# A graph convolution's epilogue on two tiles at a time: one transpose, one block-diagonal product and one split for each pair

## The chip, the cores and the metric

The kernel runs on one core of a Trainium2 chip. Times are device microseconds of that core from launch to end; the time of a kernel is the median of several executions. One further execution was run under the hardware profiler, and all rows below come from it.

## The reference

The model passes 3125 nodes of 256 features through two graph layers and two expert layers. The part that matters here is the static branch of the first graph layer: three graph convolutions in a row, each with its own 64 x 64 weights, on the first 64 features. dinv is the inverse root of a node's degree.

```
x_static = x[:, :64]
for i in range(3):
    hw  = x_static @ W_static[i]
    msg = hw[row] * (dinv[row] * dinv[col])[:, None]
    x_static = relu(segment_sum(msg, col) + b_static[i])
```

## The kernel before

The 3125 nodes are 25 tiles of 125 (T = 25, P = 125), and C0 is 64. An earlier stage has turned the 50000 edges into a matrix of counts, 25 x 25 blocks of 125 x 125 in bf16, kept on the chip (`counts_of`). A convolution is then a product of the counts with the messages. To keep f32 accuracy with bf16 operands, each tile's messages are split into three bf16 parts (`split3`), which stand side by side as 192 columns.

The kernel is written by hand in stages. Each engine runs its own list of instructions in program order, they wait for each other by semaphores, and a barrier of all engines ends each stage. `static_messages` prepares the first messages. Then `static_sums` is called twice (i = 0 and 1): it sums the messages of layer i, and makes the messages of layer i + 1 from the sums. `last_sums` does the sums of the last layer. The functions called between them, `add_high_counts`, do nothing in this run but read a register.

In static_sums before, every tile d goes through the same steps:

- TensorE, `aggregate` (L1109): 25 matmuls of bf16 blocks, with 192 columns, into the PSUM bank p_agg.
- VectorE, `update` (L1166, L1169, L1175): adds the three parts, scales by dinv and adds the own term, and takes the relu, into h_now.
- TensorE, `turn` (L1125): transposes h_now of the tile (125 x 64 in f32) into p_turn_s.
- ScalarE, `take_turned` (L1150): copies it into hT_s.
- TensorE, `multiply` (L1118): hT_s times the next layer's 64 x 64 weights, g.w_static, into p_mul_s. An f32 product shows as two matmul rows in the trace, one for each pass.
- ScalarE, `scale` (L1143): scales by dinv into scaled_s.
- VectorE, `split` (L721 to L725 by split3, then L1188): five steps that wait for each other give the three bf16 parts, and a sixth computes the own term (own) of the next layer.

The steps are staggered over a loop d (`over_tiles`): at step d TensorE aggregates tile d, multiplies tile d - 2 and turns tile d - 1, in this order; VectorE updates tile d and splits tile d - 3. All buffers between the engines are double.

In the second call GpSimd also clears an array of 3.2 MB in HBM (`clear_rows`, L1054 and L1060). SP, which issues the DMAs of most stages, has no work in static_sums. The weights of all three layers come in static_messages, in the middle of a queue of other loads.

Of the kernel before, what the change touches and what calls it, by code (L numbers as in the profile page):

```python
# [6 lines left out]
F32 = mybir.dt.float32  # L7
# [4 lines left out]
ALU = mybir.AluOpType  # L12
ACT = mybir.ActivationFunctionType
# [3 lines left out]
P = 125  # L17
# [3 lines left out]
C0 = 64  # L21
# [957 lines left out]
def static_messages(nc, g):  # L979
# [4 lines left out]
    with stage(nc) as (ctx, sem):  # L984
# [11 lines left out]
        with nc.Block() as block:  # L996
            @block.sync
            def _(sp):
                move(sp, scaled, g.both[:, 0], product_in)
                sp.dma_start(g.b_static[:], g.L0_gnn_b_static[None, :, :].to_broadcast([P, 3, C0])).then_inc(rest_in, 16)  # L1000
                sp.dma_start(g.w_static[:], g.L0_gnn_W_static.rearrange("k i o -> i k o")).then_inc(rest_in, 16)
                sp.dma_start(g.b2[:], g.L0_gnn_b2[None, :].to_broadcast([P, C0])).then_inc(rest_in, 16)
                move(sp, g.h, g.both[:, 1], rest_in)
                sp.wait_ge(rest_in, 80)
# [16 lines left out]
            def _(dve):  # L1021
# [23 lines left out]
                dve.wait_ge(rest_in, 80)  # L1045
# [22 lines left out]
def static_sums(nc, g, i):  # L1068


    now, after = g.parts[i % 2], g.parts[(i + 1) % 2]
    with stage(nc) as (ctx, sem):
        sb = lambda n, s, d: ctx.enter_context(nc.sbuf_tensor(unique(n), s, d))
        ps = lambda n: [ctx.enter_context(nc.psum_tensor(unique(f"{n}{b}"), [128, 512], F32)) for b in range(2)]
        summed, h_now = sb("summed", [P, 2, 2, C0], F32), sb("h_now", [P, 2, C0], F32)
        hT, scaled, left = sb("hT_s", [C0, 2, P], F32), sb("scaled_s", [P, 2, C0], F32), sb("left_s", [P, C0], F32)
# [7 lines left out]
        SPLIT = 6  # L1084
        row = lambda a, t: a[:, bass.ds(t, 1), :].rearrange("p a c -> p (a c)")

        def over_tiles(body):


            for d in range(T + 3):  # L1090
                body(d, d % 2)
# [4 lines left out]
        with nc.Block() as block:  # L1096
            @block.gpsimd
            def _(pool):
                if i == 1:
                    clear_rows(nc, pool, zero, g.results.rearrange("n d -> (n d)"), cleared, clear_out)  # L1100

            @block.tensor
            def _(pe):
# [33 lines left out]
            @block.scalar  # L1137
            def _(act):
                def scale(n, b):
                    act.wait_ge(multiplied, n + 1)  # L1140
                    if again(n):
                        act.wait_ge(split_step, (n - 1) * SPLIT)
                    nc.scalar.activation(scaled[:, b, :], p_mul[b][0:P, 0:C0], ACT.Copy,  # L1143
                                         scale=g.dinv_s[:, bass.ds(n, 1)]).then_inc(scaled_ready, 1)

                def take_turned(n, b):
                    act.wait_ge(h_turned, n + 1)
                    if again(n):
                        act.wait_ge(multiplied, n - 1)
                    nc.scalar.copy(hT[:, b, :], p_turn[b][0:C0, 0:P]).then_inc(turn_read, 1)  # L1150

                def body(d, b):
                    if within(d - 2):
                        scale(d - 2, b)
                    if within(d - 1):
                        take_turned(d - 1, 1 - b)

                over_tiles(body)

            @block.vector  # L1160
            def _(dve):
                V = nc.vector

                def update(d, b):
# [8 lines left out]
                    if again(d):  # L1173
                        dve.wait_ge(h_turned, d - 1)
                    V.tensor_scalar_max(h_now[:, b, :], summed[:, b, 1, :], 0.0).then_inc(h_ready, 1)  # L1175

                def split(n, b):

                    whole, c = scaled[:, b, :], [0]

                    def step(ins):
                        c[0] += 1
                        ins.then_inc(split_step, 1)
                        dve.wait_ge(split_step, n * SPLIT + c[0])

                    dve.wait_ge(scaled_ready, n + 1)
                    split3(nc, step, whole, lambda k: after[:, n, k, :], left[:])
                    V.scalar_tensor_tensor(out=g.own[:, n, :], in0=whole, scalar=g.dinv_s[:, n:n + 1],  # L1188
                                           in1=g.b_static[:, i + 1, :], op0=ALU.mult, op1=ALU.add).then_inc(split_step, 1)

                def body(d, b):
                    if within(d):
                        update(d, b)
                    if within(d - 3):
                        split(d - 3, 1 - b)
# [1567 lines left out]
def program(nc, g):  # L2763
# [9 lines left out]
    with ExitStack() as whole:  # L2773
# [10 lines left out]
        with ExitStack() as graph:  # L2784
# [17 lines left out]
            g.w_static, g.b_static = keep(graph, "w_static", [C0, 3, C0], F32), keep(graph, "b_static", [P, 3, C0], F32)  # L2802
# [57 lines left out]
```

## Time and profile before

| what | value |
|---|---|
| three executions, median (lowest to highest) | 2031.44 us (2030.98 to 2035.49) |
| profiled execution, its own time | 2032.29 us |
| span of that execution in the trace | 2030.6 us |
| TensorE, VectorE, ScalarE busy, share of the span | 84%, 47%, 25% |
| first call of static_sums: first aggregating matmul, last addition of the split | 472.61 us, 546.53 us |
| second call of static_sums: the same | 548.61 us, 622.09 us |

The time of an execution is a little longer than the span, which counts from the first to the last instruction in the trace. The two calls of static_sums take 74 us each of the 2031. Positions in the trace are microseconds from the span's start.

### The profile page before, as it was taken

The page shows a single profiled execution, that of the slowest core. Times are in us where ns is not written, and L with a number is a line of the kernel's source. Part 1 is how long each engine was busy: PE and PEld are TensorE (multiplying, and loading weights), DVE is VectorE, ACT ScalarE, POOL GpSimd, SP SyncE. Part 2 cuts the span into 40 slices and gives each one's busy share as a digit, 9 for nine tenths or more (in the row PEclk, how much of TensorE's full clock was granted, in tenths as well). Part 3 has the DMA queues.
Part 4 walks back from the last instruction along what each step waited for, and adds up shares of the span by engine and source line. Part 5 has one row for each costly group of instructions (what it writes and reads, how often), then busy time and mean ns, then how long its engine had stood idle before and what let it go on. Part 6 is the DMA issues. An engine that isn't in the chain of part 4 may idle for free. (4 is left out here: it accounts for less than half of the span.)

```text
span 2030.6 us, 31139 instructions
## 1 busy us (share of the span) xinstructions
PE 1711.1 (84%) x10397; PEld 1185.9 (58%) x10397; DVE 946.0 (47%) x2151; ACT 514.2 (25%) x1213; POOL 347.5 (17%) x441
## 2 busy tenths in 40 slices
PE   3889999966898758999679999999999743999990
PEld 2668999966898625666434445555444322656660
DVE  7988899966675642544450001010100375333334
ACT  3437888862110121112120000000000120222220
POOL 0002333320000004232200000000000001555550
PEclk8899999987898878999889999999999866999995
DMA  4113444440015143336265534435655070222217
GB/s 83 39 54 118 138 139 139 138 135 7 16 51 129 38 134 93 108 95 165 55 158 147 154 93 111 116 107 143 179 147 154 4 241 24 53 55 59 57 46 190
DMA packets 118816, 208.71 MB, mean 103 GB/s; under 512 B 31795, under 2 KB 94796, under 8 KB 118325
## 3 DMA queue, kind: packets, MB, share of 16 engines
q1 hardware_dynamic: 90123, 178.33, 31.5%
q0 software_dynamic: 25056, 23.92, 4.5%
q10 hardware_dynamic: 3524, 5.00, 0.7%
q8 instruction: 65, 1.06, 0.2%
q14 instruction: 48, 0.39, 0.1%
HBM read 141.34 MB, written 68.19 MB: 103 GB/s over the span
## 5 line engine op out<-in xcount | busy, mean ns | idle before, releaser
L2162 PE MATMUL bank_w<-strips_w,room_w 125*128 125x500 f32 (+1 forms) x700 | 266.8, 542 | 29.9 <-DVE room_w L2209 27.9
L2162 PE MATMUL bank_w<-strips_w,later_w 125*128 125x500 f32 (+1 forms) x700 | 264.1, 538 | 3.1 <-DVE aggT_w L2216 1.6
L2162 PEld LDWEIGHTS bank_w<-strips_w,room_w 125*128 125x128 f32 x700 | 127.3, 192 | 171.6 <-issue 142.8
L2162 PEld LDWEIGHTS bank_w<-strips_w,later_w 125*128 125x128 f32 x700 | 126.0, 190 | 141.6 <-issue 139.7
L826 DVE TENSOR_TENSOR hot_b<-hot_b,marks 125x1512 bf16<-125x1512 bf16 (+1 forms) x175 | 150.9, 862 | 23.1 <-DVE hot_b L819 0.5
L920 PE MATMUL p_cw<-hot_b 125*125 125x252 bf16 x625 | 151.6, 278 | 5.9 <-ACT h L875 1.2
L855 POOL COPY degs_now<-marks 125x16 bf16 (+3 forms) x175 | 92.9, 531 | 339.6 <-PE p_cw L923 189.0
L923 PE MATMUL p_cw<-hot_b 125*125 125x126 bf16 x1250 | 150.4, 220 | 0.0
L923 PEld LDWEIGHTS p_cw<-hot_b 125*125 125x125 bf16 x1250 | 145.1, 138 | 0.0
L2651 ACT ACTIVATE hidT_v<-p_h_v,b_v 128x125 f32<-128x125 f32 x232 | 65.7, 366 | 190.0 <-PE p_h_v L2610 190.0
L1912 PE MATMUL p_out_f<-w_first,hid_f 128*125 128x256 f32 x512 | 112.6, 381 | 0.8 <-ACT hid_f L1929 0.8
L1901 PE MATMUL p_hid_f<-xT_f,w_first 128*128 128x500 f32 x256 | 111.6, 595 | 0.9 <-DVE xT_f L1945 0.9
L2621 PE MATMUL p_y_v<-w_all,hidT_v 128*125 x464 | 109.9, 379 | 1.8 <-ACT hidT_v L2651 1.8
L2599 PE MATMUL p_up_v<-w_all,xT_v 128*125 x232 | 110.8, 600 | 0.7 <-DVE xT_v L2664 0.6
L819 DVE TENSOR_TENSOR hot_b<-marks,iota 125x1008 bf16<-125x1008 bf16 (+1 forms) x175 | 109.3, 625 | 2.7 <-PE p_cw L923 1.7
L2059 POOL TENSOR_TENSOR strips_w<-strips_w,ident 125x125 f32<-125x125 f32 x50 | 21.5, 433 | 490.8 <-DMA strips_w<-weights_dram 484.8
L1912 PEld LDWEIGHTS p_out_f<-w_first,hid_f 128*125 128x125 f32 x512 | 95.4, 188 | 16.5 <-ACT hid_f L1929 1.6
L875 ACT COPY h<-p_cw 125x500 f32<-125x500 f32 (+1 forms) x175 | 93.9, 536 | 15.8 <-DMA weights_dram<-h 14.9
L867 ACT CAST countT<-p_t 125x504 bf16<-125x504 f32 (+1 forms) x175 | 96.1, 549 | 6.2 <-PE p_t L911 6.2
L911 PE MATMUL p_t<-hot_b 125*125 125x126 bf16 x625 | 96.7, 249 | 0.0
L920 PEld LDWEIGHTS p_cw<-hot_b 125*125 125x125 bf16 x625 | 86.4, 138 | 11.4 <-issue 6.4
L2566 POOL DMA_INDIRECT results_dram<-y_v,out_at x58 | 71.2, 1228 | 109.5 <-DVE y_v L2671 109.5
(433 smaller groups left out, 2685.2 us busy)
## 6 DMA issues: line engine op xcount, KB each, us to landing
strips_w<-weights_dram SPq DMA_DIRECT2D x50, 875.0 KB
strips_w<-weights_dram SPq DMA_DIRECT2D x50, 492.2 KB
weights_dram<-h SPq DMA_DIRECT2D x100, 218.8 KB
w_first<-in_L_ffn_w_dram SPq DMA_DIRECT2D x16, 1024.0 KB
weights_dram<-h SPq DMA_DIRECT2D x75, 164.1 KB
w_all<-in_L_ffn_W_dram SPq DMA_DIRECT2D x16, 512.0 KB
y_u<-results_dram SPq DMA_DIRECT2D x10, 560.0 KB
strips_w<-weights_dram SPq DMA_DIRECT2D x50, 101.6 KB
```

Source lines behind the costliest of these rows:

```text
L819: V.tensor_tensor(hot[:, r, 0:2 * k * C].rearrange("p (q h z) -> p q h z", q=2 * k, z=2), ids[:, :, None, :].to_broadcast(two), g.iota[:P, ...
L826: V.tensor_tensor(hot[:, r, 2 * k * C:5 * k * C].rearrange("p (a u h z) -> p a u h z", a=3, u=k, z=2), hot[:, r, k * C:2 * k * C].rearrang ...
L867: nc.scalar.copy(turned[:, r, 0:k, :].rearrange("p u e -> p (u e)"), p_t[r][:P, 0:k * C]).then_inc(ev_t, 1)
L875: nc.scalar.copy(strip[:, r, 0:k, :], p_cw[r][:, 0:k, C:C + P]).then_inc(ev_w, 1)
L911: mm = nc.tensor.matmul(p_t[r][:P, u * C:(u + 1) * C], now[:, 1, u, 0:P], now[:, 0, u, :], start=True, stop=True)
L920: nc.tensor.matmul(p_cw[r][:, u, 0:2 * C], source, now[:, 1:3, u, :], start=True, stop=False, skip_group_check=True)
L923: mm = nc.tensor.matmul(p_cw[r][:, u, C:2 * C], source, now[:, f, u, :], start=False, stop=f == 4, skip_group_check=True)
L1901: mm = nc.tensor.matmul(p_hid[n % 3][:, 0:CP], w1[:, k, f, m * 128:(m + 1) * 128], xT[:, k, f, :], start=(f == 0), stop=(f == F - 1))
L1912: mm = nc.tensor.matmul(p_out[n % 2][0:P, 0:D], hid[:, k, m, u * P:(u + 1) * P], w2[:, k, m, :], start=(m == 0), stop=(m == M1 - 1))
L2162: mm = nc.tensor.matmul(bank[2 * c + f][:, 0:k * P], rows[:, s, f * 128:(f + 1) * 128], strips[:, n % RING, lo:lo + k * P], start=(s == 0) ...
L2599: mm = nc.tensor.matmul(p_up[b][0:P, :], xT[:, b, f, :], g.w1_all[:, bass.ds(e, 1), f, :].rearrange("p a o -> p (a o)"), start=(f == 0), s ...
L2621: mm = nc.tensor.matmul(p_y[b][0:P, 0:D], hidT[:, b, m, :], w, start=(m == 0), stop=(m == M2 - 1))
```

## The change

Turn, product and split now take two tiles at once. Tiles 2j and 2j + 1 are a pair j; there are 13, the last with one tile. The relu of the two tiles goes side by side into one h_now of 128 columns. One transpose makes of it a hT_s with 128 rows: the first tile's 64 features, and below them the second's. It is multiplied by w_two, a 128 x 128 matrix that holds the 64 x 64 weights twice along its diagonal and zeros elsewhere, so the 128 columns of the result are the two tiles' results side by side. ScalarE scales each half with its own tile's dinv. VectorE splits both halves in one, with the own terms of the two tiles behind.

At step d TensorE aggregates tile d. At an even d it then turns pair d/2 - 1, at an odd d it multiplies pair (d - 3)/2. VectorE updates tile d, and at an even d splits pair d/2 - 2. The loop has one step more.

The matrix w_two belongs to the stage: GpSimd clears it first thing, SP waits for that and loads the two blocks, and TensorE waits for the loads ahead of the first product. The load of g.w_static in static_messages is gone.

```diff
@@ static_messages, SP
-                sp.dma_start(g.w_static[:], g.L0_gnn_W_static.rearrange("k i o -> i k o")).then_inc(rest_in, 16)
@@ static_sums
-        summed, h_now = sb("summed", [P, 2, 2, C0], F32), sb("h_now", [P, 2, C0], F32)
-        hT, scaled, left = sb("hT_s", [C0, 2, P], F32), sb("scaled_s", [P, 2, C0], F32), sb("left_s", [P, C0], F32)
+        summed, h_now = sb("summed", [P, 2, 2, C0], F32), sb("h_now", [P, 2, 2, C0], F32)
+        hT, scaled, left = sb("hT_s", [2 * C0, 2, P], F32), sb("scaled_s", [P, 2, 2, C0], F32), sb("left_s", [P, 2, C0], F32)
+        w_two = sb("w_two_s", [2 * C0, 2 * C0], F32)
-        SPLIT = 6
+        SPLIT, NJ = 7, (T + 1) // 2
+        tiles = lambda j: range(2 * j, min(2 * j + 2, T))
+        size = lambda j: C0 * len(tiles(j))
+            @block.sync
+            def _(sp):
+                sp.wait_ge(w_empty, 1)
+                for k in range(2):
+                    half = slice(C0 * k, C0 * (k + 1))
+                    sp.dma_start(w_two[half, half], g.L0_gnn_W_static[i + 1]).then_inc(w_in, 16)
             @block.gpsimd
             def _(pool):
+                pool.memset(w_two[:], 0.0).then_inc(w_empty, 1)
@@ TensorE
-                def multiply(n, b):
-                    pe.wait_ge(turn_read, n + 1)
-                    if again(n):
-                        pe.wait_ge(scaled_ready, n - 1)
-                    nc.tensor.matmul(p_mul[b][0:P, 0:C0], hT[:, b, :], g.w_static[:, i + 1, :], start=True,
+                def multiply(j):
+                    b = j % 2
+                    pe.wait_ge(turn_read, j + 1)
+                    if j == 0:
+                        pe.wait_ge(w_in, 32)
+                    if j >= 2:
+                        pe.wait_ge(scaled_ready, 2 * (j - 1))
+                    nc.tensor.matmul(p_mul[b][0:P, 0:size(j)], hT[0:size(j), b, :], w_two[0:size(j), 0:size(j)], start=True,
                                      stop=True).then_inc(multiplied, 1)
-                def turn(n, b):
-                    pe.wait_ge(h_ready, n + 1)
-                    if again(n):
-                        pe.wait_ge(turn_read, n - 1)
-                    nc.tensor.transpose(p_turn[b][0:C0, 0:P], h_now[:, b, :], g.ident[0:P, 0:P]).then_inc(h_turned, 1)
+                def turn(j):
+                    b = j % 2
+                    pe.wait_ge(h_ready, tiles(j)[-1] + 1)
+                    if j >= 2:
+                        pe.wait_ge(turn_read, j - 1)
+                    nc.tensor.transpose(p_turn[b][0:size(j), 0:P],
+                                        h_now[:, b].rearrange("p u c -> p (u c)")[:, 0:size(j)],
+                                        g.ident[0:P, 0:P]).then_inc(h_turned, 1)
                 def body(d, b):
                     if within(d):
                         aggregate(d, b)
-                    if within(d - 2):
-                        multiply(d - 2, b)
-                    if within(d - 1):
-                        turn(d - 1, 1 - b)
+                    if d % 2 and 0 <= d // 2 - 1 < NJ:
+                        multiply(d // 2 - 1)
+                    if d % 2 == 0 and 0 <= d // 2 - 1 < NJ:
+                        turn(d // 2 - 1)
@@ ScalarE, scale
+                    for u, n in enumerate(tiles(j)):
+                        nc.scalar.activation(scaled[:, b, u, :], p_mul[b][0:P, u * C0:(u + 1) * C0], ACT.Copy,
+                                             scale=g.dinv_s[:, n:n + 1]).then_inc(scaled_ready, 1)
@@ VectorE, split
+                    dve.wait_ge(scaled_ready, last)
+                    split3(nc, step, whole, lambda k: after[:, first:last, k, :], left[:, 0:last - first, :])
+                    for u, n in enumerate(tiles(j)):
+                        V.scalar_tensor_tensor(out=g.own[:, n, :], in0=whole[:, u, :], scalar=g.dinv_s[:, n:n + 1],
+                                               in1=g.b_static[:, i + 1, :], op0=ALU.mult, op1=ALU.add).then_inc(split_step, 1)
```

TensorE's list of the first call of static_sums before, from its start: p_agg_1 is the aggregate (xr and counts are two places where counts are kept), p_turn_s_1 the turn, p_mul_s_1 the product; behind the names stand the partitions and columns of the result.

```order
L1109 MATMUL p_agg_1<-xparts,xr 125x192 x50
L1125 MATMUL p_turn_s_1<-ident,h_now 64x125
L1109 MATMUL p_agg_1<-xparts,xr 125x192 x25
L1118 MATMUL p_mul_s_1<-w_static,hT_s 125x64
L1125 MATMUL p_turn_s_1<-ident,h_now 64x125
L1109 MATMUL p_agg_1<-xparts,xr 125x192 x25
```

The same place on TensorE after the change, with the same names:

```order
L1122 MATMUL p_agg_1<-xparts,xr 125x192 x75
L1142 MATMUL p_turn_s_1<-ident,h_now 128x125
L1122 MATMUL p_agg_1<-xparts,xr 125x192 x25
L1134 MATMUL p_mul_s_1<-w_two_s,hT_s 125x128
L1122 MATMUL p_agg_1<-xparts,counts 125x192 x25
```

The first turn has moved behind the third aggregate and the first product behind the fourth. A product and a turn no longer stand next to each other: each has an aggregate of 25 on both sides.

VectorE's list of one tile in the middle of the first call before, the update of one tile and the split of an earlier one:

```order
L1166 TENSOR_REDUCE summed<-p_agg_1 125x64
L1169 SCALAR_TENSOR_TENSOR summed<-summed,dinv_s,own 125x64
L1175 TENSOR_SCALAR h_now<-summed 125x64
L721 CAST parts<-scaled_s 125x64
L722 TENSOR_TENSOR left_s<-scaled_s,parts 125x64
L723 CAST parts<-left_s 125x64
L724 TENSOR_TENSOR left_s<-left_s,parts 125x64
L725 CAST parts<-left_s 125x64
L1188 SCALAR_TENSOR_TENSOR own<-scaled_s,dinv_s,b_static 125x64
```

The same place on VectorE after the change, from the end of one split through the odd and the next even tile's updates to the end of the next split:

```order
L1211 SCALAR_TENSOR_TENSOR own<-scaled_s,dinv_s,b_static 125x64 x2
L1188 TENSOR_REDUCE summed<-p_agg_1 125x64
L1191 SCALAR_TENSOR_TENSOR summed<-summed,dinv_s,own 125x64
L1197 TENSOR_SCALAR h_now<-summed 125x64
L1188 TENSOR_REDUCE summed<-p_agg_1 125x64
L1191 SCALAR_TENSOR_TENSOR summed<-summed,dinv_s,own 125x64
L1197 TENSOR_SCALAR h_now<-summed 125x64
L721 CAST parts<-scaled_s 125x2x64
L722 TENSOR_TENSOR left_s<-scaled_s,parts 125x128
L723 CAST parts<-left_s 125x2x64
L724 TENSOR_TENSOR left_s<-left_s,parts 125x128
L725 CAST parts<-left_s 125x2x64
```

The odd tile's update now stands behind a whole split of two tiles, and two updates stand between one split and the next.

## Rows read from the trace of the kernel before

**Rows 1.** Busy time of each engine by stretches, with the granted clock.

```profile
core 0: us, PE busy (x) PEld busy (x) DVE busy (x) ACT busy (x) POOL busy (x), PEclk, DMA share, GB/s
482.00:541.00 59.00, 58.86 (x620) 54.50 (x619) 44.76 (x194) 11.09 (x46) 0.00 (x0) 1.00 0.01 2
...
548.60:556.00 7.40, 7.39 (x59) 7.39 (x60) 1.33 (x5) 0.26 (x1) 2.76 (x2) 0.65 0.25 58
```

**Rows 2.** Who waited for whom, both calls: us in total, times, longest.

```profile
ACT scaled_s L1143 <- PE p_mul_s L1118: 99.2, 46, 2.2
...
PE p_mul_s L1118 <- ACT hT_s L1150: 3.4, 4, 1.4
```

**Rows 3.** Timeline of TensorE, one tile: start, duration, instruction, shapes, count.

```profile
505.80 0.43 PE L1118 MATMUL p_mul_s<-w_static,hT_s 64*125 64x64 f32 x2
506.15 0.29 PE L1125 MATMUL p_turn_s<-ident,h_now 125*64 125x125 f32 x1
506.29 2.23 PE L1109 MATMUL p_agg<-xparts,counts 125*125 125x192 bf16 x25
508.44 0.43 PE L1118 MATMUL p_mul_s<-w_static,hT_s 64*125 64x64 f32 x2
```

**Rows 4.** Timeline of TensorE, the aggregates of tiles 2 and 24, first call.

```profile
479.81 2.23 PE L1109 MATMUL p_agg<-xparts,xr 125*125 125x192 bf16 x25
...
538.04 2.23 PE L1109 MATMUL p_agg<-xparts,counts 125*125 125x192 bf16 x25
```

**Rows 5.** Timeline of TensorE, the second call's first turn, without a product.

```profile
554.69 0.74 PE L1109 MATMUL p_agg<-parts,xr 125*125 125x192 bf16 x7
555.26 0.27 PE L1125 MATMUL p_turn_s<-ident,h_now 125*64 125x125 f32 x1
555.37 0.25 PE L1109 MATMUL p_agg<-parts,xr 125*125 125x192 bf16 x1
```

**Rows 6.** Timeline of TensorE in last_sums: two turns, two products, an aggregate.

```profile
658.52 0.38 PE L1260 MATMUL p_turn_l<-ident,h 125*64 125x125 f32 x2
659.14 1.13 PE L1266 MATMUL p_out_l<-wa_l,hT_l 65*125 65x256 f32 x4 [0.24 <-ACT hT_l L1298]
660.11 0.25 PE L1281 MATMUL p_agg_l<-xparts,counts 125*125 125x192 bf16 x1
```

**Rows 7.** The product of last_sums by its line: duration in ns, min/median/max.

```profile
L1266 PE MATMUL p_out_l<-wa_l,hT_l x50: 379/379/482, 651.8 to 699.4; 65*125 65x256 f32 x50
```

**Rows 8.** Timeline of TensorE in the first stage: a product of 128 rows.

```profile
76.47 0.33 PE L299 MATMUL bank_a<-w_a,hid_a 128*125 128x64 f32 x2
76.64 0.28 PE L326 MATMUL bank_a<-value_a,place_a 125*125 125x125 bf16 x2
```

**Rows 9.** Timeline of VectorE behind the first call's last aggregate, four splits.

```profile
540.31 0.36 DVE L1166 TENSOR_REDUCE summed<-p_agg 125x64 f32<-125x192 f32 x1 [0.34 <-PE p_agg L1109]
...
541.13 0.18 DVE L721 CAST parts<-scaled_s 125x64 bf16<-125x64 f32 x1
...
542.33 0.28 DVE L1188 SCALAR_TENSOR_TENSOR own<-scaled_s,dinv_s,b_static 125x64 f32<-125x64 f32 x1
542.53 0.19 DVE L721 CAST parts<-scaled_s 125x64 bf16<-125x64 f32 x1
...
546.53 0.28 DVE L1188 SCALAR_TENSOR_TENSOR own<-scaled_s,dinv_s,b_static 125x64 f32<-125x64 f32 x1
```

**Rows 10.** Two subtractions on VectorE by their lines, 64 and 320 columns.

```profile
L724 DVE TENSOR_TENSOR left_s<-left_s,parts x25: 224/225/226, 486.3 to 546.0; 125x64 f32<-125x64 f32 x25
...
L1037 DVE TENSOR_TENSOR scaled<-scaled,xparts x10: 491/492/493, 457.2 to 468.4; 125x320 f32<-125x320 f32 x10
```

**Rows 11.** GpSimd's work in the second call, and a stretch behind it.

```profile
548.37 1.17 POOL L1054 MEMSET zero_s<- 125x1280 f32 x1 [110.39 <-POOLq L63]
549.86 1.82 POOL L1060 DMA_DIRECT2D results_dram<-zero_s  x1 [0.32 <-POOL zero_s L1054]
...
556.00:576.00 20.00, 20.00 (x216) 18.64 (x214) 13.54 (x59) 3.40 (x14) 0.00 (x0) 1.00 0.32 131
```

More of the change, by code:

```diff
@@ L1000, in _ @@
                 sp.dma_start(g.b_static[:], g.L0_gnn_b_static[None, :, :].to_broadcast([P, 3, C0])).then_inc(rest_in, 16)
-                sp.dma_start(g.w_static[:], g.L0_gnn_W_static.rearrange("k i o -> i k o")).then_inc(rest_in, 16)
                 sp.dma_start(g.b2[:], g.L0_gnn_b2[None, :].to_broadcast([P, C0])).then_inc(rest_in, 16)
                 move(sp, g.h, g.both[:, 1], rest_in)
-                sp.wait_ge(rest_in, 80)
+                sp.wait_ge(rest_in, 64)
             @block.scalar
@@ L1044, in _ @@
                         subtract(m, k)
-                dve.wait_ge(rest_in, 80)
+                dve.wait_ge(rest_in, 64)
                 dve.wait_ge(own_done, NM)
@@ L1083, in static_sums @@
         weighted = sem("weighted_s")
-        SPLIT = 6
+        SPLIT, NJ = 7, (T + 1) // 2
+        tiles = lambda j: range(2 * j, min(2 * j + 2, T))
+        size = lambda j: C0 * len(tiles(j))
         row = lambda a, t: a[:, bass.ds(t, 1), :].rearrange("p a c -> p (a c)")
         def over_tiles(body):
-            for d in range(T + 3):
+            for d in range(T + 4):
                 body(d, d % 2)
@@ L1138, in _, with scale, take_turned @@
             def _(act):
[L1139 to L1150, printed above, removed]
+                def scale(j):
+                    b = j % 2
+                    act.wait_ge(multiplied, j + 1)
+                    if j >= 2:
+                        act.wait_ge(split_step, (j - 1) * SPLIT)
+                    for u, n in enumerate(tiles(j)):
+                        nc.scalar.activation(scaled[:, b, u, :], p_mul[b][0:P, u * C0:(u + 1) * C0], ACT.Copy,
+                                             scale=g.dinv_s[:, n:n + 1]).then_inc(scaled_ready, 1)
+                def take_turned(j):
+                    b = j % 2
+                    act.wait_ge(h_turned, j + 1)
+                    if j >= 2:
+                        act.wait_ge(multiplied, j - 1)
+                    nc.scalar.copy(hT[0:size(j), b, :], p_turn[b][0:size(j), 0:P]).then_inc(turn_read, 1)
                 def body(d, b):
[L1153 to L1156, printed above, removed]
+                    if d % 2 and 0 <= d // 2 - 1 < NJ:
+                        scale(d // 2 - 1)
+                    if d % 2 == 0 and 0 <= d // 2 - 1 < NJ:
+                        take_turned(d // 2 - 1)
                 over_tiles(body)
@@ L1172, in update, with split @@
                     dve.wait_ge(before_relu, d + 1)
[L1173 to L1179, printed above, removed]
+                    if d >= 4 and d % 2 == 0:
+                        dve.wait_ge(h_turned, d // 2 - 1)
+                    V.tensor_scalar_max(h_now[:, d // 2 % 2, d % 2, :], summed[:, b, 1, :], 0.0).then_inc(h_ready, 1)
+                def split(j):
+                    first, last = tiles(j)[0], tiles(j)[-1] + 1
+                    whole, c = scaled[:, j % 2, 0:last - first, :], [0]
                     def step(ins):
@@ L1183, in step @@
                         ins.then_inc(split_step, 1)
[L1184 to L1189, printed above, removed]
+                        dve.wait_ge(split_step, j * SPLIT + c[0])
+                    dve.wait_ge(scaled_ready, last)
[3 more added lines that the diff above has]
+                                               in1=g.b_static[:, i + 1, :], op0=ALU.mult, op1=ALU.add).then_inc(split_step, 1)
                 def body(d, b):
@@ L1193, in body @@
                         update(d, b)
-                    if within(d - 3):
-                        split(d - 3, 1 - b)
+                    if d % 2 == 0 and 0 <= d // 2 - 2 < NJ:
+                        split(d // 2 - 2)
                 if i == 0:
@@ L2801, in program @@
             g.parts, g.own = (g.xparts, keep(graph, "parts", [P, T, 3, C0], BF16)), keep(graph, "own", [P, T, C0], F32)
-            g.w_static, g.b_static = keep(graph, "w_static", [C0, 3, C0], F32), keep(graph, "b_static", [P, 3, C0], F32)
+            g.b_static = keep(graph, "b_static", [P, 3, C0], F32)
             g.dinv_s, g.b2 = keep(graph, "dinv_s", [P, T], F32), keep(graph, "b2", [P, C0], F32)
```

1 line of the change is left out of this document (added).

## The prediction

> **What bounds the kernel now.** The page's averages over the span say nothing of the stage that changes, so I cut the first call of static_sums out by a stretch. From 482 to 541 us TensorE works 58.86 of 59.00 us at a granted clock of 1.00, the 2.4 GHz level, while VectorE works 44.76 [rows 1]. The list of waits agrees: ScalarE stood 99.2 us for the products, TensorE only four times and 3.4 us in all for ScalarE [rows 2]. So the order of TensorE's own instructions sets the pace, and a tile's worth of time saved there shortens the stage, until VectorE is the slower one or the tail behind the last aggregate begins, which is VectorE's.
>
> **One tile now.** TensorE's instructions of one tile [rows 3]: 25 aggregating matmuls in 2.23 us, of which the last one is 0.25, so they start every 1.98/24 = 0.0825 us. The product begins 0.17 us after the last of them has started, the turn 0.35 us after the product, the next aggregate 0.14 us after the turn. From product to product a tile takes 508.44 - 505.80 = 2.64 us. Over the whole steady part the aggregate of tile 2 starts at 479.81 and that of tile 24 at 538.04 [rows 4]: 58.23 us for 22 tiles, 2.647 each. Its 25 aggregating matmuls alone would be 25 x 0.0825 = 2.063; product and turn add 0.584.
>
> **What a turn costs alone.** At the start of the second call a turn stands between two aggregates without a product: the aggregate's last matmul starts at 555.18 (554.69 + 0.74 - 0.25), the turn 0.08 later, the next aggregate 0.11 after it [rows 5]. A turn alone adds 0.11. So the product of 64 columns adds 0.584 - 0.11 = 0.47.
>
> **Why the product is so dear.** It runs as two passes with weights of 64 rows and 125 columns. In last_sums the product hT x wa is of the same kind with 65 rows and 256 columns: four passes take 659.14 to 660.11, 0.97 us with 0.10 us of exposed weight load ahead of the first, so 0.217 a pass and 0.109 for 128 columns; the aggregate behind it starts with no gap left over [rows 6]. That 0.10 is also the difference of 482 and 379 ns, the longest and the usual pass [rows 7]. In the first stage a product of 128 rows and only 64 columns stands ahead of bf16 matmuls: two passes in 0.17 us [rows 8], against 0.35 for the 64-row product here. I read from this that the 64-row product pays about 0.09 us on entering (0.17 against 0.08) and the rest on leaving, and that a product of 65 or 128 rows does not. The Trainium skill, "TensorEngine Tiling (Array Packing)", section Key Properties, says that changing the tiling mode drains the engine, and counts a contraction of 64 as a mode of its own; the rows agree, and by that rule the drain goes and the product is priced as below. The skill's "TensorE: Matmul & The Clock Gate", section LDWEIGHTS, speaks against it: the load's time depends on the columns, not on the contraction; if that were all, the 64 rows would not be what costs, and the sum would be that of the first rival.
>
> **The change on TensorE, per pair of tiles.**
> - Removed: one turn and one product of two.
> - The remaining turn has weights of 128 columns instead of 64 and still moves 125 columns: 0.11. No row has it behind an aggregate with its semaphore long up. A load of f32 weights of 125 columns takes 0.10 [rows 7], and the aggregating matmul over it covers 0.08: I add 0.02. Bounds: 0 (fully covered) and 0.10 (not at all).
> - The remaining product has 128 rows and moves 128 columns: 2 x 0.109 = 0.218 from [rows 6], and the same 0.02 for its first load. Upper bound: that of the first rival.
> - A pair therefore costs 50 x 0.0825 + 0.13 + 0.238 = 4.49 us instead of 5.29.
>
> From the first matmul of tile 2 to that of tile 24 there are now 22 aggregates, 11 turns and 11 products: 45.38 + 11 x 0.368 = 49.42 against 58.23, **8.8 us less a call**. The turn of tile 0, which stood ahead of tile 2's aggregate, is gone as well: 0.1.
>
> **VectorE.** Updating a tile (reduce, add, relu) takes 541.13 - 540.31 = 0.82, splitting one 542.53 - 541.13 = 1.40 [rows 9]. One split of two tiles has the same five steps at 128 columns and two additions of 0.20 spacing. A subtraction takes 225 ns at 64 columns and 492 at 320 [rows 10]: 1.04 ns a column, 0.07 for 64 more. Five such steps add 0.33 and the second addition 0.20: 1.93. The casts may grow less; with no growth at all it is 1.60. A pair then needs 2 x 0.82 + 1.93 = 3.57 of 4.49 us. The order matters: behind the even tile's aggregate stand its update, a split of two tiles and only then the odd tile's update, for which the next turn waits. That is done 0.1 + 0.82 + 1.93 + 0.82 = 3.67 us after the even aggregate; the turn is due two aggregates, a turn and a product later, 4.4 us after it. So 0.75 us is spare.
>
> **The tail.** After the last aggregate VectorE now does one update and four splits, from 540.31 to 546.53 + 0.28, 6.50 us. It will do one update, two splits of two and one of one: 0.82 + 2 x 1.93 + 1.48 = 6.16, the last split with the full 0.28 of its last addition. Tile 24's product waits for the split before last to free its buffer, and is scaled while the last split of two runs. Gain 0.3 a call.
>
> **Covered at no cost.** The doubled matrix is cleared by GpSimd and loaded by two issues on SP, idle in this stage. In the second call these stand ahead of clear_rows: its memset of 1280 columns takes 1.17 us and its transfer of 3.2 MB (3125 rows of 1 KB) is issued at 549.86 [rows 11], while the two loads of 16 KB wait only for a memset of 128 columns, so they are issued ahead of it or beside it. The first product is due two aggregates and a turn after 555.26 [rows 5], near 559.5. ScalarE scales twice per pair as before. The load of w_static that left static_messages was behind the transfers that VectorE waits for.
>
> **Sum.** 2 x (8.8 + 0.1 + 0.3) = 18.4 us. The profiled execution took 2032.29 us (span 2030.6), so 2013.9; the three runs have a median of 2031.44, 0.85 lower, so **2013.0 us**. Alone, this case spans 2010 to 2017: both weight loads fully exposed add 2 x 22 x 0.08 = 3.5, fully covered take off 0.9, the casts 0.5. Each stage begins at the lower level of the clock (1.2 GHz): a mean of 0.65 over the second call's first 7.40 us [rows 1] is 5.2 us of it. I take 0.8 us more or less of that at each restart, half of it lost work, over the few stages that follow: 1.5 either way.
>
> **The rivals.**
> 1. *The product keeps its price.* If the gap is not of the 64 rows, a pair's product costs 0.47 + 2 x 0.054 = 0.58 and not 0.238: 11 x 0.34 x 2 = 7.5 us given up, 2020.5 us. Against it stand [rows 6, 8]; for it, that no row has exactly this neighbourhood.
> 2. *The doubled matrix comes late in the second call.* The transfer of clear_rows shares the engines until about 577: 58 GB/s over the 7.40 us to 556 are 0.43 MB [rows 1], and the other 2.8 of 3.2 MB need 21 us at 131 GB/s [rows 11]. If the loads landed only behind it, the first product would wait from 559.5, 17.5 us: 2030.5, no measurable change. Against it: they are issued first.
> 3. *VectorE becomes the bound, and the kernel is slower.* The place is the turn's wait for the odd tile's relu. With a split of two above 1.93 + 0.75 = 2.7 us TensorE begins to wait, and a pair then takes 1.64 us and the split. Pairs and tails together lose all of the gain at a split of 3.4 us (11 pairs and a tail with two such splits). At 4.0, near three times a single split, as if writes in two runs of 64 columns were slow: 22 x (5.64 - 5.29) + 2 x (2.30 + 8.00 - 6.50) = 15.3 us longer, 2046.7. Against it: the slope with width [rows 10].
>
> **Chances.** Main case 0.75, rival 1 0.14, rival 2 0.03, rival 3 with a wait of which only part of the gain is left 0.03, rival 3 beyond the break-even 0.03, anything else 0.02. A difference under 0.2% (4 us) can hardly be told from none. Faster 0.94, same 0.03, slower 0.03. The range reaches up to rival 1: 2010 to 2021.
>
> **What the next profile would show.** In the steady part a product row of 128 columns that starts 0.08 to 0.11 after the last aggregate matmul, and the next aggregate 0.22 after it; tile 2 to tile 24 in 49.4 us; no idle time before a turn; a split of two of 1.6 to 1.93 us; the two loads landed before 553. The prediction is wrong if the product's row still begins 0.17 after the aggregate (rival 1), if TensorE's idle time ends on VectorE's relu (rival 3), or if one long idle stands ahead of the first product of the second call (rival 2).

## The result, and the profile after

The changed kernel took 2008.9 us (median of 4 runs, 2007.9 to 2012.26) against 2031.29 for the kernel before beside it: ratio 0.9891, interval 0.9876 to 0.9906. Timed again on two chips it came to 0.9898 (0.9882 to 0.9914) and 0.9894 (0.9874 to 0.9914). It is faster, by 20.6 to 22.4 us in the three comparisons, where 18.4 were forecast; 2008.9 lies 1.1 us below the forecast range. The profiled execution took 2008.43 us, its span 2006.3.

Busy time by stretches, answering to [rows 1]: the first call from 482 us to its last aggregates, and the start of the second.

```profile
core 0: us, PE busy (x) PEld busy (x) DVE busy (x) ACT busy (x) POOL busy (x), PEclk, DMA share, GB/s
482.00:530.00 48.00, 48.00 (x569) 47.85 (x567) 33.20 (x134) 8.34 (x32) 0.00 (x0) 1.00 0.01 2
538.06:545.46 7.40, 7.40 (x72) 7.40 (x73) 1.68 (x6) 0.00 (x0) 2.89 (x2) 0.79 0.26 59
```

TensorE is still never idle while the tiles run, and VectorE's share fell from 76 to 69%. The waits of both calls (answering to [rows 2]) say the same: ScalarE waits for the products, TensorE for almost nothing.

```profile
ACT scaled_s L1164 <- PE p_mul_s L1134: 46.1, 24, 2.0
...
PE p_mul_s L1134 <- ACT hT_s L1172: 1.4, 4, 0.4
```

TensorE's timeline of one pair, answering to [rows 3], and the first and the last turn of two tiles in the call, which stand behind the aggregates of tiles 2 and 24, answering to [rows 4]:

```profile
480.53 0.27 PE L1142 MATMUL p_turn_s<-ident,h_now 125*128 125x125 f32 x1
...
489.48 0.27 PE L1142 MATMUL p_turn_s<-ident,h_now 125*128 125x125 f32 x1
489.59 2.23 PE L1122 MATMUL p_agg<-xparts,counts 125*125 125x192 bf16 x25
491.65 0.41 PE L1134 MATMUL p_mul_s<-w_two_s,hT_s 128*125 128x128 f32 x2
491.90 2.23 PE L1122 MATMUL p_agg<-xparts,counts 125*125 125x192 bf16 x25
493.96 0.27 PE L1142 MATMUL p_turn_s<-ident,h_now 125*128 125x125 f32 x1
...
529.79 0.27 PE L1142 MATMUL p_turn_s<-ident,h_now 125*128 125x125 f32 x1
```

From turn to turn a pair takes 493.96 - 489.48 = 4.48 us, where it took 5.29 [rows 4]. The aggregate's last matmul starts at 489.59 + 2.23 - 0.25 = 491.57, the product 0.08 later, the next aggregate 0.25 after the product. From the first of these turns to the last there are 49.26 us. Like the 58.23 of [rows 4] they hold 22 aggregates with their turns and products.

VectorE between the two turns and behind the call's last aggregate, answering to [rows 9]:

```profile
490.51 0.22 DVE L721 CAST parts<-scaled_s 125x128 bf16<-125x128 f32 x1
...
491.94 0.48 DVE L1211 SCALAR_TENSOR_TENSOR own<-scaled_s,dinv_s,b_static 125x64 f32<-125x64 f32 x2
492.33 0.35 DVE L1188 TENSOR_REDUCE summed<-p_agg 125x64 f32<-125x192 f32 x1
...
493.04 0.20 DVE L1197 TENSOR_SCALAR h_now<-summed 125x64 f32<-125x64 f32 x1
...
529.99 0.36 DVE L1188 TENSOR_REDUCE summed<-p_agg 125x64 f32<-125x192 f32 x1 [0.93 <-PE p_agg L1122]
...
535.67 0.28 DVE L1211 SCALAR_TENSOR_TENSOR own<-scaled_s,dinv_s,b_static 125x64 f32<-125x64 f32 x1
```

A split of two takes 492.33 - 490.51 = 1.82 us. The odd tile's relu ends at 493.24, and the turn that needs it starts at 493.96: 0.72 us spare. From the last aggregate's reduce to the last own there are 5.96 us, where 6.50 stood.

The second call's doubled matrix, answering to [rows 5, 11] (GpSimd, then TensorE):

```profile
537.82 0.20 POOL L1111 MEMSET w_two_s<- 128x128 f32 x1 [65.42 <-POOLq L63]
537.96 1.17 POOL L1053 MEMSET zero_s<- 125x1280 f32 x1
539.45 1.82 POOL L1059 DMA_DIRECT2D results_dram<-zero_s  x1 [0.32 <-POOL zero_s L1053]
...
545.88 2.23 PE L1122 MATMUL p_agg<-parts,xr 125*125 125x192 bf16 x25
547.95 0.41 PE L1134 MATMUL p_mul_s<-w_two_s,hT_s 128*125 128x128 f32 x2
```

Its first product stands where TensorE's order puts it, 0.07 us after the aggregate's last matmul: the matrix was there.

**Where the time came from.** The kernel before and the changed one were each profiled three times, in pairs. The mean span fell by 21.7 us (2030.6, 2027.4, 2024.5 to 2006.3, 2006.2, 2005.0). Of this the two calls, from the first aggregating matmul to the last own, give 9.75 and 9.97 (74.19, 73.52, 73.66 to 63.52, 64.47, 64.12 in the first). The rest is not of the stage: +0.6 in last_sums, +2.0 behind it, less 0.5 ahead of the first call and 0.2 in the gap between the calls. What of the 2.0 belongs to the change was not tested: that part of the span took 1333.5, 1333.8 and 1329.3 us before and 1331.2, 1330.2 and 1329.2 after, so the pairs differ by 2.3, 3.6 and 0.2, and the kernel before by over 4 from itself.

What a call lost to the clock is read at its start. These are the first 8 us of the first call, of the second and of last_sums: the kernel before, in the first pair (the execution of [rows 1]) and in the third.

```profile
472.62:480.62 8.00, 8.00 (x61) 8.00 (x62) 5.13 (x8) 0.26 (x1) 0.00 (x0) 0.62 0.01 3
548.61:556.61 8.00, 8.00 (x66) 8.00 (x67) 1.67 (x6) 0.26 (x1) 2.75 (x2) 0.68 0.26 61
624.18:632.18 8.00, 8.00 (x70) 8.00 (x71) 1.73 (x6) 0.00 (x0) 0.07 (x1) 0.71 0.31 92
```

```profile
471.60:479.60 8.00, 8.00 (x68) 8.00 (x69) 5.32 (x8) 0.26 (x1) 0.00 (x0) 0.69 0.01 3
547.08:555.08 8.00, 8.00 (x70) 8.00 (x71) 1.68 (x6) 0.26 (x1) 2.74 (x2) 0.72 0.26 63
622.46:630.46 8.00, 8.00 (x72) 8.00 (x73) 1.73 (x6) 0.00 (x0) 0.00 (x0) 0.74 0.31 92
```

The same for the changed kernel, in the first pair and in the third:

```profile
472.44:480.44 8.00, 8.00 (x74) 8.00 (x75) 5.33 (x8) 0.00 (x0) 0.00 (x0) 0.76 0.03 7
538.06:546.06 8.00, 8.00 (x79) 8.00 (x80) 1.76 (x7) 0.00 (x0) 2.89 (x2) 0.81 0.26 63
603.15:611.15 8.00, 8.00 (x80) 8.00 (x81) 1.93 (x7) 0.00 (x0) 0.07 (x1) 0.82 0.37 98
```

```profile
472.03:480.03 8.00, 8.00 (x67) 8.00 (x68) 5.33 (x8) 0.00 (x0) 0.00 (x0) 0.68 0.03 7
538.11:546.11 8.00, 8.00 (x74) 8.00 (x75) 1.68 (x6) 0.00 (x0) 2.77 (x2) 0.76 0.28 66
603.58:611.58 8.00, 8.00 (x78) 8.00 (x79) 1.73 (x6) 0.00 (x0) 0.07 (x1) 0.80 0.36 96
```

TensorE is busy throughout in all twelve; only the granted clock differs, and with it the matmuls that fit in. The work lost in 8 us is 8 x (1 - clock): 3.04, 2.56 and 2.32, in all 7.9 us, in the first profile of before, and 1.92, 1.52 and 1.44, in all 4.9, in the first of after. So 3.0 us come from here in this first pair, whose spans differ by 24.3. In the third pair it is 6.8 against 6.1. With the second pair (6.6 and 6.8) the means are 7.1 and 5.9: 1.2 us. Taking each call's own loss off its length, a call gained 9.46 to 9.62 us in all three pairs, 9.54 in the mean: **19.1 us** is what the change saves in the stage.

### The profile page after: what moved, and what is told of

Same layout as the page of the kernel before. It is cut to its first block and busy times, and to the rows that moved or that the text cites. A ratio compares the mean times of both kernels' runs of the same rounds, so it can differ in the third digit from the quotient of the medians.

```text
span 2006.3 us, 30738 instructions
## 1 busy us (share of the span) xinstructions
PE 1687.4 (84%) x10325; PEld 1173.3 (58%) x10325; DVE 925.3 (46%) x2031; ACT 509.5 (25%) x1189; POOL 348.2 (17%) x443
```

## The experiments

My theory: the price is that of the 64 rows between instructions of 125 rows on TensorE, some 0.3 us a tile, and the pairing saves a part of its own besides. First rival: the rows don't matter, and the pairing alone saves. For the size of the whole: the surplus over the sum is the clock at the restarts, against a hidden gain of the change. Each ratio is to the kernel before, run beside it.

| kernel | us | ratio (95%) | a pair, steady part | tails, us |
|---|---|---|---|---|
| before, profiled a second time | 2029.11 | | 5.294 | 6.55, 6.54 |
| before, profiled a third time | 2026.19 | | 5.294 | 6.55, 6.55 |
| changed, second timing | 2008.52 | 0.9898 (0.9882 to 0.9914) | 4.478 | 6.00, 6.12 |
| changed, third timing | 2007.11 | 0.9894 (0.9874 to 0.9914) | 4.478 | 6.00, 6.12 |
| 65 rows in before | 2014.69 | 0.9930 (0.9913 to 0.9947) | 4.726 | 6.55 |
| pairs with 64 rows | 2020.43 | 0.9973 (0.9962 to 0.9984) | 5.058 | 5.99, 6.12 |
| changed, tiles split singly | 2012.65 | 0.9932 (0.9919 to 0.9945) | 4.478 | 7.95, 7.96 |
| changed, earlier split | 2009.91 | 0.9899 (0.9883 to 0.9915) | 4.478 | 4.85 |
| before, dummies | 2020.10 | 0.9969 (0.9958 to 0.9980) | 5.294 | 6.56 |
| changed, dummies | 2000.73 | 0.9873 (0.9858 to 0.9887) | 4.478 | 6.00, 6.12 |
| both: dummies, earlier split | 1999.06 | 0.9863 (0.9841 to 0.9886) | 4.478 | 4.93, 4.92 |
| the same, fewer dummies | 2001.72 | 0.9880 (0.9861 to 0.9898) | 4.478 | 4.92, 4.92 |

The pair is the time from the instruction behind tile 2's aggregate to the one behind tile 24's, in the first call, over 11; the tail runs from the last aggregate's end to the last own's.

**Both kernels once more.**

> The kernel before, unchanged, in another profiled execution. In the first profile the lower clock level (0.5) lasted 6.1, 5.2 and 4.7 us after the first aggregating matmul of the two static_sums calls and of last_sums; after the change 3.9, 3.0 and 2.9, which is worth 3.1 us of the gain. Theory A (where the rise falls is scatter of the execution): this look shows other values than 6.1, 5.2, 4.7, anywhere between 2.8 and 6.2, and the span moves by up to half the difference. Theory B (the change causes it): 6.1, 5.2 and 4.7 again within 0.3.

> The changed kernel, unchanged, timed in five rounds. Theory A (clock restarts are scatter): about 18.4 us of the sum plus 0.3 of the tail, a ratio near 0.991 (2012 to 2013 us); the lower level lasts anything between 2.8 and 6.2 us at the three starts. Theory B (the change causes them): ratio 0.989 (2009), 3.9, 3.0 and 2.9 us again.

The steady parts came out at 58.23 and 49.26 us again to the second decimal. What moved between executions was the clock at the starts and the parts of the span ahead of and behind the three stages.

**Before, with one more row.** One zero row under hT_s and under w_static makes the product 65 rows and leaves its result as it is.

```
-        hT = sb("hT_s", [C0, 2, P], F32)
+        hT = sb("hT_s", [C0 + 1, 2, P], F32)
...
+                pool.memset(g.w_static[C0:C0 + 1, :, :], 0.0)
...
+                pool.memset(hT[C0:C0 + 1, :, :], 0.0)
```

> The kernel before, tile by tile, with one row of zeros added to the weights and to hT, so that the product has 65 rows and not 64; the result is the same. Theory (the 64 rows cost, by a drain on entering and leaving): product and turn add 0.107 + 0.13 + 0.03 to an aggregate instead of 0.584, the tile takes about 2.33 us instead of 2.647, at which VectorE (2.31 us a tile) is just as long; 22 x 0.315 x 2 = 13.9 us less, about 2017.5, ratio 0.9931, without pairing anything. Rival (the product costs 0.47 whatever its rows): 2.65 us a tile and no change, 2031.

TensorE's timeline of one tile in it:

```profile
491.54 2.22 PE L1114 MATMUL p_agg<-xparts,counts 125*125 125x192 bf16 x25
493.60 0.35 PE L1125 MATMUL p_mul_s<-w_static,hT_s 65*125 65x64 f32 x2
493.80 0.27 PE L1132 MATMUL p_turn_s<-ident,h_now 125*64 125x125 f32 x1
493.91 2.22 PE L1114 MATMUL p_agg<-xparts,counts 125*125 125x192 bf16 x25
```

Against [rows 3] the product starts 0.08 instead of 0.17 after the aggregate's last matmul, the turn 0.20 instead of 0.35 after the product, the aggregate 0.11 instead of 0.14 after the turn. A tile takes 2.363 us for 2.647: 0.284 less for a row of zeros, 6.25 us a call in the steady part. The two passes of the product have moved together too: their line lasts 0.35 us for 0.43, so some 0.08 of the 0.284 was lost between them. The first rival falls. The gain (ratio 0.9930) is about two thirds of the change's.

**The pairs, with 64 rows.** The changed kernel with its order and buffers, but two turns of 64 columns and two products of 64 rows at each place.

```
-                    nc.tensor.matmul(p_mul[b][0:P, 0:size(j)], hT[0:size(j), b, :], w_two[0:size(j), 0:size(j)], ...)
+                    for u, n in enumerate(tiles(j)):
+                        mm = nc.tensor.matmul(p_mul[b][0:P, u * C0:(u + 1) * C0], hT[:, b, u, :], w_two[0:C0, 0:C0], ...)
...
```

> The changed kernel with the doubled matrix undone: both tiles of a pair are turned and multiplied in the changed kernel's steps, but each with its own turn of 64 columns and its own product of 64 rows, two turns together and two products together; ScalarE copies both turned tiles in one, the split stays paired. Theory (the 64 rows cost by a drain on entering and on leaving, now paid once a pair, and each pass still waits for its load): 4.125 + 2 x 0.107 + 0.80 = 5.14 us a pair, that is 2 x 11 x 0.15 + 1.2 = 4.5 us less than before, 2026. Rival (the gain is from the order of the steps, a turn and a product a whole aggregate apart): close to the changed kernel, 2012.

Its timeline on TensorE:

```profile
487.36 0.65 PE L1135 MATMUL p_mul_s<-w_two_s,hT_s 64*125 64x64 f32 x4
487.93 2.28 PE L1122 MATMUL p_agg<-xparts,counts 125*125 125x192 bf16 x25
490.05 0.38 PE L1145 MATMUL p_turn_s<-ident,h_now 125*64 125x125 f32 x2
490.26 2.23 PE L1122 MATMUL p_agg<-xparts,counts 125*125 125x192 bf16 x25
```

From the product to the next aggregate 0.57 us pass for four passes of 64 columns, where the changed kernel takes 0.25 for two of 128. A pair costs 5.058 (5.14 was expected), so 0.58 more than the changed kernel's. That is close to 2 x 0.284 = 0.57, but not the same price found twice: the second turn is in it (0.21 us to the next aggregate here, 0.11 in the changed kernel), and two passes more, while the 64 rows are entered and left once a pair and not twice. So the price of the rows is read from the 65-row kernel alone. From there the change splits in two: of the 0.82 a pair that it saves, 0.57 belongs to the rows, and 0.25 (4.726 - 4.478) to doing two tiles in one. Setting two tiles side by side with their 64 rows kept saves 0.24 (5.294 - 5.058), so the order of the steps is not the whole gain.

**The changed kernel, splitting each tile by itself.** VectorE goes back to five steps at 64 columns per tile; the rest stays.

```
-                    if d % 2 == 0 and 0 <= d // 2 - 2 < NJ:
-                        split(d // 2 - 2)
+                    if within(d - 4):
+                        split(d - 4)
```

> The changed kernel with one part undone: VectorE splits tile by tile, one tile a step, tile d - 4 at step d; turn and product stay paired. Theory: VectorE then needs 0.82 + 1.40 + 0.1 = 2.32 us a tile against TensorE's 2.24, so it becomes the bound: 4.64 a pair instead of 4.48, 22 x 0.16 = 3.6 us, and a tail of four splits or more, 0.5 to 2 us a call: 2013 to 2016. Rival (TensorE's part is the whole gain and the paired split only tidies up): the same time as the changed kernel within 1 us.

I expected VectorE to become the bound; that was wrong. Its timeline shows why:

```profile
488.83 0.36 DVE L1188 TENSOR_REDUCE summed<-p_agg 125x64 f32<-125x192 f32 x1
...
491.05 0.35 DVE L1188 TENSOR_REDUCE summed<-p_agg 125x64 f32<-125x192 f32 x1
...
493.31 0.36 DVE L1188 TENSOR_REDUCE summed<-p_agg 125x64 f32<-125x192 f32 x1
```

An update and a split take 491.05 - 488.83 = 2.22 us, so two of each 4.44, and a pair 4.48: VectorE just keeps up, TensorE's pair is unchanged. The joint split is worth nothing in the steady part. The tail is 1.95 us longer here in the first call and 1.84 in the second, 3.8 us in all; part of that is the order of this edit, by which five single splits are left behind the last aggregate, where the kernel before had four. The ratio lies 0.0038 above the changed kernel's (7.7 us); the profiled execution of this kernel was its fastest (2007.57 of up to 2015.33), so what lengthened the others isn't seen.

**The changed kernel, splitting one step earlier.**

```
-                    if d % 2 == 0 and 0 <= d // 2 - 2 < NJ:
-                        split(d // 2 - 2)
+                    if d % 2 and 0 <= d // 2 - 1 < NJ:
+                        split(d // 2 - 1)
```

> The changed kernel with the split of a pair one step earlier, right after the odd tile's update in the step of its product, where the scaled product is ready 0.1 us after VectorE is. Theory (TensorE is the bound of the steady part, VectorE of the tail): the pair stays at 4.48 us, and behind the last aggregate stand one split of two less the part already done, so the tail is 4.8 us instead of 6.0: 1.2 us less per call, 2.4 in all, ratio to the kernel before 0.9878 if that of the changed kernel is 0.989. Rival (VectorE's order is already what paces the pair): the pair changes by more than 0.05 us, and the time moves by more than 2.2 us beyond the tail.

The tails did become 1.15 and 1.3 us shorter, and the time didn't fall. The first 8 us of the three starts:

```profile
471.91:479.91 8.00, 8.00 (x63) 8.00 (x64) 5.25 (x8) 0.00 (x0) 0.00 (x0) 0.64 0.03 7
537.05:545.05 8.00, 8.00 (x65) 8.00 (x66) 1.67 (x6) 0.00 (x0) 2.89 (x2) 0.66 0.26 62
602.04:610.04 8.00, 8.00 (x66) 8.00 (x67) 1.73 (x6) 0.00 (x0) 0.07 (x1) 0.66 0.30 91
```

They lose 8.3 us, 2.4 more than the mean of 5.9 of the changed kernel: as much as the tails saved. The first of them lies ahead of any changed instruction's effect, so part of this is chance. The part behind last_sums, which this edit doesn't touch, was longer as well: 1332.9 us, 2.7 above the changed kernel's mean. These are rows of one execution; what kept the median of six at 2009.91 is not shown.

**The clock held up by dummy matmuls**, in both kernels. 100 matmuls whose results nobody reads stand ahead of the first call, some between the tail's steps and some behind its last product. The lines are those of the changed kernel; the kernel before has 12 ahead of each of two steps, and 32 behind.

```
+                    if T <= d < T + 3:
+                        warm(8)
...
+                warm(36)
```

> The kernel before, with matmuls whose results nobody reads added on TensorE where it idles: 100 in static_messages, and 12 ahead of each product and 32 behind the last in the tail of each static_sums call. Theory (low clock at the starts of the three stages is what it costs, 4.2 to 6.1 us each at half speed in the two looks at the kernel before): no low clock in the first microseconds of the two calls and of last_sums, each 2 to 3 us shorter, in all 6 to 8 us less than before, 2023. Rival (the clock is low at these starts whatever TensorE did ahead): no change, or slower by what the added matmuls delay the tail.

> The changed kernel with the same added matmuls (100 in static_messages; 8 ahead of each product and turn of the tail and 36 behind the last). Theory: the three starts at full clock, 4 to 6 us less than the changed kernel, 2003; and without that scatter the difference to warm_before is the work taken out, 19.1 to 20 us. Rival (the change itself shortens the low stretches): here the difference to warm_before is smaller than that of the two kernels, 18 or less, since nothing is left to shorten.

By the middle of their ratios both became faster than without dummies, and their difference is 19.4 us (spans 19.9). But only a part of what the dummies gave lies where they were meant to act. Beside the profiles of the third pair, taken on the same chip, the three starts lost 5.1 us for 6.8 in the kernel before, and 1.7 for 6.1 in the changed one. As much again lies behind last_sums, where there are no dummies: 3.5 us (1325.8 for 1329.3) and 4.7 (1324.5 for 1329.2). This part took 1324.5 to 1325.8 us in the four kernels with dummies and 1326.3 to 1333.8 in the ten profiles without; whether the dummies cause that, and how, is not shown. So the 6 to 8 us expected of the kernel before were met, but only in part for the reason given. The starts are not quite alike either. Stretches of the first call's start in the kernel before, then in the changed one:

```profile
470.00:472.00 2.00, 1.60 (x12) 1.60 (x13) 1.41 (x1) 0.00 (x0) 0.00 (x0) 0.68 0.01 4
472.00:474.00 2.00, 2.00 (x14) 2.00 (x14) 1.97 (x2) 0.00 (x0) 0.00 (x0) 0.50 0.00 0
474.00:476.00 2.00, 2.00 (x26) 2.00 (x25) 1.10 (x4) 0.00 (x0) 0.00 (x0) 0.97 0.04 8
```

```profile
474.00:476.00 2.00, 1.82 (x22) 1.82 (x23) 1.63 (x1) 0.00 (x0) 0.15 (x1) 1.00 0.05 12
476.00:478.00 2.00, 2.00 (x27) 2.00 (x26) 1.97 (x3) 0.00 (x0) 0.00 (x0) 1.00 0.08 17
```

In the kernel before the clock still fell to 0.50 for a short while at each of the three starts; in the changed one it stayed at 1.00 at both calls' starts and fell only at that of last_sums (0.79 over the first 8 us). A call takes 72.95 us there and 61.73 here, of which 1.7 us is that clock by the three stretches (2 x 0.32, 2 x 0.50, 2 x 0.03), so 9.5 is the change: the same 19 us for two calls as without dummies. The difference of the whole executions comes near this in part by luck: the changed kernel's first call began 3.8 us later (474.18 against 470.40), where its calls were 22.4 us shorter.

**Again, and both edits together.** In the combined kernels, too, the 100 dummies stand once, ahead of the first call.

> The changed kernel unchanged. If the surplus over the sum (18.4 us forecast, 19.1 read from the stages, 22.4 and 20.7 by two timings) is scatter of the clock's rises and of stages that the change doesn't touch, the three clock rises of this profile fall anywhere between 2.8 and 6.1 us and the ratio lands at 0.990 to 0.991 with as good a chance below the earlier 0.9898 as above. If it belongs to the change, the ratio is 0.9890 to 0.9898 again and the three rises lie below those of the kernel before on the same chip.

> The kernel before, unchanged, for the same question: by scatter its three clock rises lie anywhere between 2.8 and 6.1 us, and stages that the change doesn't touch differ by 1 to 2 us from its earlier profiles; if the surplus belongs to the change, all three rises lie above those of the changed kernel.

> The changed kernel with dummy matmuls (100 ahead of each call's first tile, 8 ahead of each of the three tail steps, 36 behind the last product), and the split of a pair of tiles moved one step earlier. Two theories of why the early split brought nothing (2009.91 us against 2008.52) though each call's tail became 1.15 to 1.3 us shorter. Theory A: the gain is real and was eaten by later clock rises at the three starts and by the second network stage, which scatter from one execution to the next; with the clock held high by the dummies the gain appears: 2000.73 less 2.3, about 1998.4, ratio 0.9862 of the kernel before, against 0.9873 without the early split. Theory B: the early split itself delays what follows the call, so that nothing is gained with the clock held either: 0.9873 as without it, or more.

The starts of this third pair are in the section above: at the first one the changed kernel lost more than before (0.68 against 0.69), at the second and third less. So the first is chance. The later ones may belong to the change, but other kernels speak against it: with 65 rows, and the tail of before, the later starts lost only 2.0 and 1.8 us, and with the earlier split 2.7 each. Six profiles are too few to settle it. With the clock held, the second call took 60.59 us instead of 61.78, but the gaps behind the calls grew from 1.84 to 2.8. In the combined kernel VectorE's last own and TensorE's dummies stood so:

```profile
532.95 0.28 DVE L1228 SCALAR_TENSOR_TENSOR own<-scaled_s,dinv_s,b_static 125x64 f32<-125x64 f32 x1
...
531.03 3.19 PE L1128 MATMUL p_warm<-xparts,counts 125*125 125x192 bf16 x36
536.01 4.17 PE L1136 MATMUL p_agg<-parts,xr 125*125 125x192 bf16 x48 [1.80 <-PEq L63]
```

The dummies end at 534.2, 1.0 us after the own, and held the next call up. With fewer behind the last product:

> The kernel of warm_split_early with 25 instead of 36 dummy matmuls behind the last product. There the dummies ran until 534.2 us, 1.0 us after the call's last work on VectorE (533.23), and the next call began 1.8 us after the dummies' end: the gap from the last work to the next call had grown from 1.84 to 2.8 us. Theory A (the dummies held the next call up): 11 fewer, at 0.083 us each, end 0.9 us earlier, the gaps are 1.85 to 1.95 us again, and two of them give 1.8 us: ratio 0.9854 against 0.9863. Theory B (the earlier split itself holds up what follows): the gaps stay at 2.8 us and the ratio at 0.9863. If the clock falls in the gap after fewer dummies, a call begins with a low clock and 2 to 3 us are lost again: the rows of the granted clock at the second call's start tell.

```profile
530.74 2.28 PE L1128 MATMUL p_warm<-xparts,counts 125*125 125x192 bf16 x25
534.83 5.41 PE L1136 MATMUL p_agg<-parts,xr 125*125 125x192 bf16 x63 [1.81 <-PEq L63]
```

The gaps went back to 1.90 and 2.00, as theory A says, and the profiled execution was the fastest of all (1996.09). The other three took 2001.56 to 2002.4, so the median shows no gain over the kernel with more dummies; what differs in them has no trace. Among the three changed kernels with dummies the intervals overlap, and they overlap that of the changed kernel (0.9894); only their middles lie below it.

## Why the prediction was right in its mechanism, and where its size was off

- *TensorE's order bounds the stage.* Right: 48.00 of 48.00 us busy.
- *The 64-row product is dear in entering and leaving, and 128 rows are not.* Right in the main: one row of zeros saved 0.284 us a tile, 0.57 a pair. Rival 1, with its chance of 0.14, is out. Of the 0.284, 0.09 was lost on entering, as read, but some 0.08 between the product's two passes, which the prediction counted as leaving. The Trainium skill, "TensorEngine Tiling (Array Packing)", section Key Properties, has the rule that a change of tiling mode drains the engine; the trace agrees as far as there is a price on entering (0.09) and, behind the second pass, on leaving (some 0.1). The part between two passes of one product is no change of mode, and its cause stays open.
- *A pair of 4.49 us, 8.8 us less a call.* 4.478 and 8.97. The 0.02 for an uncovered weight load was nothing for the turn, which adds the 0.11 that it added before. The product takes 0.25 to the next aggregate, where 0.238 was forecast with its 0.02. Both start 0.08 us after the aggregate's last matmul, no later than a further aggregating matmul would.
- *Turn of tile 0, 0.1.* It is gone from TensorE's order; it is too small to be read apart from the clock there.
- *VectorE has 0.75 us spare; a split of two takes up to 1.93.* 0.72 and 1.82; no wait. Rival 3 is out, and tile-by-tile splits would not have brought it on either.
- *The tail, 0.34 less.* 0.54 and 0.42: the split was shorter than the 1.93 assumed.
- *The doubled matrix is covered.* Right; rival 2 is out.
- *The sum of 18.4.* 19.1 by the stages. The 0.7 us are the pair and the tail above, and would have left the time inside the range.
- **The step that failed** is the last term of the sum, "1.5 either way" for the clock at the restarts, with nothing for the rest of the span. In the first pair of profiles, whose spans differ by 24.3 us, the stage gave 19.1, the three starts 3.0 and the part behind last_sums 2.3. In the other pairs the starts gave -0.2 and 0.7, the part behind 3.6 and 0.2. Between executions of one kernel the three starts together lose from 4.9 to 6.8 us (changed) and from 6.6 to 7.9 (before). The mean of 1.2 us over three pairs was within the term; the single comparison was not, and the range's lower end of 2010, only 3 us under the forecast, had no room for it. Put on the 2031.44 of the forecast, the two later ratios give 2010.7 and 2009.9, at the range's end, so the miss by 1.1 us is in part the chance of this one comparison.

Open stay: why the later starts lose less after the change in all three pairs, whether the earlier split provokes a later rise of the clock, what shortens the part behind last_sums, and what made the slower executions with fewer dummies.

## What to carry to other kernels

A product between others that changes the number of rows from 125 to 64 and back costs more than its own passes; look at the gaps on both sides of it, and try one zero row more before restructuring. Where a stage begins after an idle time, what a shorter stage gains should be read on the stage less its low-clock start, and a forecast of the whole needs a range for each such start. A stretch of VectorE work that is hidden in the steady part may still shorten the stage, because the same work stands uncovered in the tail; whether the whole gets faster by it has to be timed, and with the earlier split it did not.

## What the runs showed of the hardware

One extra row of zeros took 0.284 us off a tile (2.647 to 2.363) and 6.25 us off a call's steady part: between instructions of 125 rows, 64 rows are dearer than 65, and part of the price (some 0.08 us) lies between the two passes of the product itself. Some two hundred matmuls without a purpose, on a TensorE that was idle, made the kernel before 6.6 us faster (2020.10 against 2026.66), but by the profiles only 1.7 us of it lie at the three starts, where the clock was at 0.50 for a shorter time; more lies behind last_sums, in stages without dummies, and why is open. And a stage that became shorter by 1.2 us gained nothing once: in the one execution with rows, the next starts lost more to the clock, and the stages behind took longer.
